# A vision-transformer block on one core: tile 0's patch sums behind four input chunks, K ahead of the softmax sums, and input chunks issued by two engines

### Which function is being tuned?

```python
h = concatenate([cls, einsum('bnd,ed->bne', patches, W) + b], axis=1) + pos_embed
x = layernorm(h)
q, k, v = (einsum('ihm,bpm->bpih', W_Q, x) + b_Q, einsum('ihm,bpm->bpih', W_K, x) + b_K,
           einsum('ihm,bpm->bpih', W_V, x) + b_V)
s = where(tril, einsum('bpih,bqih->bipq', q, k) / sqrt(64), -1e5)
z = einsum('bpih,biqp->bqih', v, softmax(s, axis=-1))
h = h + einsum('idh,bqih->bqd', W_O, z) + b_O
x = layernorm(h)
quantize = lambda W: clip(round(W / (mean(abs(W)) + 1e-5)), -1, 1)
h = h + einsum('bsf,df->bsd', relu(einsum('bsd,fd->bsf', x, quantize(W1)) + b1), quantize(W2)) + b2
```

### What does the change do?

Four chunks, not three, are taken for all tiles before tile 0 is finished. Chunks 1, 3 and 5 are issued by ACT, ahead of its first conversion, and chunks 0, 2 and 4 by SP. ACT converts the last chunk in two pieces. Tile 0 is normalised by DVE from its PSUM bank; the first stage's smaller tasks are put in another order on ACT, DVE and GpSimd, and the value products use other banks. In the head pairs, DVE moves K out of PSUM before it takes the softmax sums; half of the query projection of pair 2 goes ahead of the scores of pair 1; the mean magnitudes and the ternary weights come later. In the feed-forward layer two products change places, and one output product of tile 4 goes ahead of a transpose. The diff, with unchanged lines mostly cut:

```diff
...
 PIECE = DIM + 128
-EARLY = 3
+EARLY = 4
...
         S_BANK, T_BANK, Z_BANK, J_BANK = B[0:2], B[2:4], B[4:6], B[6:8]
-        V_BANK = [(B[5], B[2], B[3], B[4])[n % 4] for n in range(2 * NT)]
-        TOTAL = B[0][:, 40:42]
+        V_BANK = [B[n] for n in (5, 0, 1, 2, 3, 4, 5, 2, 3, 4)]
+        TOTAL = B[5][:, 0:2]
...
         def _(sp):
-            for k in range(KP):
+            for k in range(0, KP, 2):
...
             inverse_root(1, rs0)
+            values_weights_lo(0, 1)
             values_weights_lo(1, 0)
-            inverse_root(2, rs0)
-            values_weights_lo(1, 1)
-            inverse_root(3, rs0)
-            inverse_root(4, rs0)
+            for i in range(2, NT):
+                inverse_root(i, rs0)
...
                                    ALU.subtract).then_inc(wq_ready, 1)
-            pool.wait_ge(shift_ready, NT)
+            pool.wait_ge(shift_ready, NT - 1)
...
                 pool.wait_ge(h_ready, i + 1)
-                pool.wait_ge(xn_done, i + 1)
+                if i:
+                    pool.wait_ge(xn_done, i)
+                else:
+                    pool.wait_ge(xn_first, 1)
...
             for j in range(PAIRS):
+                if j == 0:
+                    pool.wait_ge(ld_wqk, 16)
+                if j == 1:
+                    split_pair(j + 2, j % 2)
                 for h in range(2):
                     differences(j, h)
-                if j < PAIRS - 2:
-                    if j == 0:
-                        pool.wait_ge(ld_wqk, 16)
+                if j < PAIRS - 2 and j != 1:
                     split_pair(j + 2, j % 2)
                 for h in range(2):
                     divided(j, h)
                 if 2 <= j < 6:
                     out_weights_lo(j - 2)
-            for i in range(NT):
+            for i in range(NT - 1):
                 inverse_root(NT + i, rs1)
             t0, t1, _, _ = FFN_CHUNKS[0]
             for f in range(FT):
+                if f == 1:
+                    inverse_root(2 * NT - 1, rs1)
...
                 n = TILES[t][1]
-                act.wait_ge(shift_ready, i + 1)
+                act.wait_ge(shift_ready, i)
...
                 act.activation(xw_hi[:, k, a:b], xw_sb[:, k, a:b], ACT.Copy).then_inc(xwh_done, 1)
+            for k in range(1, KP, 2):
+                act.dma_start(xw_sb[:, k, :], xw[k]).then_inc(ld_xw[k], 16)
             inputs_hi(0, 0, PIECE)
             inputs_hi(0, PIECE, XWC)
-            for k in range(1, KP):
+            for k in range(1, KP - 1):
                 inputs_hi(k, 0, XWC)
+            inputs_hi(KP - 1, 0, PIECE)
+            inputs_hi(KP - 1, PIECE, XWC)
             act.wait_ge(ld_small, 16)
             act.wait_ge(filled, 5)
             act.activation(first[0:FIRST, :], first_sb[:, :], ACT.Copy).then_inc(fh_done, 1)
-            for k in range(KD):
+            def values_weights_hi(k):
                 act.wait_ge(ld_wv[k], 16)
                 act.activation(wv_hi[:, k, :], wv_sb[:, k, :], ACT.Copy).then_inc(wvh_done, 1)
+
+            values_weights_hi(0)
             embedded(0)
+            values_weights_hi(1)
             embedded(1)
-            normalised0(0)
             transposed_hi(act, 0)
-            embedded(2)
             normalised0(1)
             transposed_hi(act, 1)
+            embedded(2)
+            values_out(0)
+            values_out(1)
+            normalised0(2)
             embedded(3)
-            normalised0(2)
-            values_out(0)
+            transposed_hi(act, 2)
             embedded(4)
-            transposed_hi(act, 2)
+            values_out(2)
             normalised0(3)
-            values_out(1)
             normalised0(4)
-            values_out(2)
...
                 act.wait_ge(proj_done, 4 * j + c + 1)
+                if (j, c) == (2, 0):
+                    act.wait_ge(s_done, 4)
...
                               ALU.subtract).then_inc(first_ready, 1)
-            inputs_lo(KP - 1, KP + 1, PIECE, XWC)
+            inputs_lo(KP - 1, KP + 2, PIECE, XWC)
...
                 dve.wait_ge(rstd_ready, i + 1)
-                if i < NT:
+                if i == 0:
+                    dve.wait_ge(h_ready, 1)
+                    dve.tensor_scalar(xn[0:n, t, :], B[0][0:n, 0:DIM], mv[0:n, t, 0:1], w,
+                                      ALU.subtract, ALU.mult).then_inc(xn_first, 1)
+                elif i < NT:
...
             together(variance0(0))
+            together(variance0(1), refine0(0))
+            together(refine0(1))
+            transposed_lo(0)
             values_weights_lo(0, 0)
-            together(variance0(1), refine0(0))
-            values_weights_lo(0, 1)
             together(variance0(2))
-            transposed_lo(0)
-            together(refine0(1))
-            together(refine0(2), variance0(3))
             transposed_lo(1)
-            together(variance0(4), refine0(3))
+            values_weights_lo(1, 1)
+            together(variance0(3), refine0(2))
+            together(variance0(4))
+            transposed_lo(2)
+            together(refine0(3))
             together(refine0(4))
-            transposed_lo(2)
-            sum_of_magnitudes(0)
             transposed_lo(3)
             transposed_lo(4)
+            sum_of_magnitudes(0)
             for h in range(2):
-                dve.wait_ge(h_ready, h + 1)
+                dve.wait_ge(v_ready, h + 2)
                 dve.memset(S_BANK[h][:, :], 0.0).then_inc(zeros_ready, 1)
-            sum_of_magnitudes(1)
...
             keys(0, 1)
-            dve.wait_ge(total_done, 1)
-            dve.tensor_scalar(gate[:, 0:2], TOTAL, 1.0 / (DIM * FF), EPS,
-                              ALU.mult, ALU.add).then_inc(gam_done, 1)
-            dve.wait_ge(gam_done, 1)
-            dve.tensor_scalar(gate[:, 2:4], gate[:, 0:2], -0.5, None, ALU.mult).then_inc(gate_done, 1)
-            dve.wait_ge(gate_done, 1)
-            dve.tensor_scalar(gate[:, 0:2], gate[:, 0:2], 0.5, None, ALU.mult).then_inc(gate_ready, 1)
-            dve.wait_ge(gate_ready, 1)
+            sum_of_magnitudes(1)
+
+            def gates():
+                dve.wait_ge(total_done, 1)
+                dve.tensor_scalar(gate[:, 0:2], TOTAL, 1.0 / (DIM * FF), EPS,
+                                  ALU.mult, ALU.add).then_inc(gam_done, 1)
+                dve.wait_ge(gam_done, 1)
+                dve.tensor_scalar(gate[:, 2:4], gate[:, 0:2], -0.5, None, ALU.mult).then_inc(gate_done, 1)
+                dve.wait_ge(gate_done, 1)
+                dve.tensor_scalar(gate[:, 0:2], gate[:, 0:2], 0.5, None, ALU.mult).then_inc(gate_ready, 1)
+                dve.wait_ge(gate_ready, 1)
             signs = chain(ternary(0), ternary(1))
-            for _ in range(3):
-                next(signs)
...
             for j in range(PAIRS):
+                if j == PAIRS - 1:
+                    attended_lo(j - 2, 0)
                 masked_scores(j, 0)
                 masked_scores(j, 1)
+                if j == PAIRS - 1:
+                    attended_lo(j - 2, 1)
                 largest(j, 0)
                 largest(j, 1)
-                if j >= 2:
+                if 2 <= j < PAIRS - 1:
                     attended_lo(j - 2, 0)
                     attended_lo(j - 2, 1)
-                if j < 2:
-                    next(signs)
                 for h in range(2):
+                    if 0 < j < PAIRS - 1:
+                        keys(j + 1, h)
                     sums(j, h)
                     inverse_sums(j, h)
-                    if 0 < j < PAIRS - 1:
-                        keys(j + 1, h)
                 if j == 0:
                     keys(1, 0)
                     keys(1, 1)
-                if j != 1 and j < 6:
+                    gates()
+                if 2 <= j < 7:
                     next(signs)
-            for j in (PAIRS - 2, PAIRS - 1):
-                attended_lo(j, 0)
-                attended_lo(j, 1)
+            attended_lo(PAIRS - 2, 0)
+            attended_lo(PAIRS - 2, 1)
+            for _ in signs:
+                pass
+            attended_lo(PAIRS - 1, 0)
+            attended_lo(PAIRS - 1, 1)
...
                 if i < NT:
-                    pe.wait_ge(xn_done, i + 1)
+                    pe.wait_ge(xn_done if i else xn_first, i or 1)
...
                 last.then_inc(xt_done, 1)
-            def values(i):
+            def values(i, which=(0, 1, 2), halves=(0, 1)):
+
                 t, n = TILES[i]
-                for half in range(2):
+                for half in halves:
                     at = 2 * i + half
-                    if 1 <= at < 4:
-                        pe.wait_ge(h_ready, at + 2)
-                    elif at >= 4:
-                        pe.wait_ge(v_ready, at - 3)
+                    if 0 in which:
+                        if 1 <= at < 6:
+                            pe.wait_ge(h_ready, at)
+                        elif at >= 6:
+                            pe.wait_ge(v_ready, (1, 4, 5, 6)[at - 6])
```

(55 more changed lines are left out.)

### Where does the old version spend its time?

The page is one execution under the profiler, slowest core; times in us unless marked ns, Lnnn a source line. Parts: engine busy times, 40 slices in busy tenths (PEclk is TensorE's granted clock), DMA queues, the critical chain, the costliest instruction groups (busy, mean ns, idle before and its releaser), DMA issues.

```text
span 120.2 us, 4218 instructions
## 1 busy us (share of the span) xinstructions
PE 114.8 (95%) x1735; PEld 106.2 (88%) x1735; DVE 85.8 (71%) x215; ACT 64.0 (53%) x141; POOL 68.6 (57%) x97
## 2 busy tenths in 40 slices
PE   6989999999999999999999999999999999999990
PEld 6768997789877899999999999999999998999990
DVE  0649987879895898779797979777037898215382
ACT  4368845965035435566666665555230138986740
POOL 6100177399208839799999999646001147899000
PEclk9999999999999999999999999999999999999999
DMA  3899999984556530000000000000000000000014
GB/s 120 262 384 408 423 426 427 421 298 91 121 147 130 134 109 0 5 0 5 5 0 5 5 0 5 5 0 8 0 5 0 0 5 0 0 0 0 5 44 158
DMA packets 3946, 12.52 MB, mean 104 GB/s; under 512 B 914, under 2 KB 1545, under 8 KB 3416
## 3 DMA queue, kind: packets, MB, share of 16 engines
q1 hardware_dynamic: 3730, 11.78, 27.6%
q10 hardware_dynamic: 198, 0.47, 2.0%
HBM read 9.21 MB, written 0.61 MB: 82 GB/s over the span
## 4 chain that ended last, share of the span: by engine, by line
PE 86%; DMA 7%; SPq 2%; DVE 1%; issue 1%; ACT 1%; DVEq 0%
PE bank L942 23%; PE bank L1021 12%; PE bank L857 12%; PE bank L1080 8%; PE bank L1000 7%; PE bank L1065 7%; DMA xw_sb<-in_xw 7%; PE bank L984 5%; PE bank L970 5%; PE bank L823 4%; PE bank L835 2%; SPq L255 2%; ACT xw_hi L441 1%; PE bank L896 1%; DVE xw_lo L577 0%
## 5 line engine op out<-in xcount | busy, mean ns | idle before, releaser
L315 POOL TENSOR_TENSOR rs<-ve,power 128x1 f32<-128x1 f32 (+1 forms) x10 | 6.2, 621 | 27.1 <-DVE ve L607 27.1
L942 PE MATMUL bank<-xn_hi,wqk_hi 128*128 128x296 f32 x64 | 20.4, 319 | 0.0
L942 PE MATMUL bank<-xn_lo,wqk_hi 128*128 128x296 f32 x64 | 19.1, 299 | 0.0
L942 PE MATMUL bank<-xn_hi,wqk_lo 128*128 128x296 f32 x64 | 19.1, 299 | 0.0
L354 POOL TENSOR_TENSOR SM<-SM,top 128x296 f32<-128x296 f32 x16 | 12.0, 770 | 10.5 <-DVE top L733 10.5
L479 ACT ACTIVATE qk<-bank,cols 128x296 f32<-128x296 f32 x16 | 8.1, 508 | 10.5 <-PE bank L942 10.5
L359 POOL TENSOR_TENSOR probs<-probs,rinv 128x296 f32<-128x296 f32 x16 | 12.6, 806 | 1.6 <-DVE rinv L744 1.6
L942 PEld LDWEIGHTS bank<-xn_hi,wqk_hi 128*128 128x128 f32 x64 | 12.0, 188 | 0.6
L857 PE MATMUL bank<-wv_split,xn_hi 128*128 128x512 f32 (+1 forms) x40 | 12.5, 407 | 0.0
L942 PEld LDWEIGHTS bank<-xn_lo,wqk_hi 128*128 128x128 f32 x64 | 12.1, 189 | 0.1
L942 PEld LDWEIGHTS bank<-xn_hi,wqk_lo 128*128 128x128 f32 x64 | 12.0, 188 | 0.0
(11 more groups left out here) (90 smaller groups left out, 330.2 us busy)
## 6 DMA issues: line engine op xcount, KB each, us to landing
xw_sb<-in_xw SPq DMA_DIRECT2D x6, 424.0 KB, 6.3
w_sb<-in_w SPq DMA_DIRECT2D x2, 1024.0 KB, 10.9
wqk_sb<-in_wqk SPq DMA_DIRECT2D x1, 1536.0 KB, 15.3
Vc<-Vt SPq DMA_DIRECT2D x11, 128.0 KB
wv_sb<-in_wv SPq DMA_DIRECT2D x2, 512.0 KB, 7.0
wo_sb<-in_wo SPq DMA_DIRECT2D x1, 1024.0 KB, 18.0
wqk_sb<-in_wqk SPq DMA_DIRECT2D x1, 512.0 KB, 8.1
out<-late SPq DMA_DIRECT2D x4, 128.0 KB, 1.7
```

What stands on the lines that cost most here:

```text
L942: last = mm(J_BANK[half][:, 0:HALF], a[:, w], b[:, k, tok], start=(m == 0), stop=(m == len(terms) - 1))
```

### What were the times without the change?

| what | value |
|---|---|
| time, median of 3 runs | 121.92 us (121.7 to 122.21) |
| profiled execution: time, span | 122.2 us, 120.2 us |
| PE busy | 114.8 us (95%) |
| PEld busy (weight loads, beside PE) | 106.2 us (88%) |
| DVE busy | 85.8 us (71%) |
| POOL busy | 68.6 us (57%) |
| ACT busy | 64.0 us (53%) |
| mean granted TensorE clock | 0.999 of full |
| chain that ended last | PE 86%, DMA 7%, SP's queue 2%, DVE 1%, ACT 1% |

### Did it help?

The kernel now needs 2.9% more time.

The changed kernel takes 125.39 us (median of 4 runs, 124.86 to 125.59) against 121.81 us for the kernel before on the same chip: ratio 1.0292, 95% interval [1.0237, 1.0346]. It is 3.6 us slower. The profiled execution took 124.86 us, with a span of 123.1 us; PE is busy 115.7 us (94%), and the granted clock is 1.00 as before.

What follows compares the result with a forecast made beforehand. TensorE is hardly ever idle from about 12.6 to 117 us, so its gapless start and the few later gaps set the end. 121.92 - 0.4 (first stage) - 0.5 (head pairs) - 0.2 (issue) = 120.8 us, range 119.6 to 122.0.

Steps and rivals of the forecast that it cites:

- 0.2 us gained: Input loading: two issuing queues hand over all chunks 1.2 us sooner; first lands later, last somewhat sooner; 0.2 us gained.
- strongest way to slower: Input loading: chunks 0 and 1 land together, over 1 us later than chunk 0 before; TensorE never recovers; 122.8 us.
- 0.4 us net: First stage: chunk 3's products for tiles 1 to 4 fill about 0.7 us of gaps, less 0.3 us new wait.
- a new wait in tile 0's normalisation: First stage: fewer products cover tile 0's normalisation, though DVE does it straight from PSUM; 0.3 us lost.
- K in front of the softmax sums: Head pairs: with six projection products ahead of the second scores, removes the 41.47 us stretch and smaller ones; 0.5 us gained.
- The wait at 41.47 us: Head pairs: a stretch of 0.54 us on the chain of the kernel before, which the change should remove.
- the moved work at nothing: Last head pairs: the moved sign work fits DVE's free time; no gain or loss counted.

### Why was the prediction wrong?

Forecast was 120.8 us, a gain of 1.1 us; measured was 125.39 us, 3.6 us slower than the kernel before.

**The main cause is the issue by two engines.** The forecast counted it as 0.2 us gained, since the last chunk lands sooner. The landings came as foreseen: chunk 0 was converted from 5.00 us in place of 3.85 us, and the last chunk's conversion ended about 1 us sooner. But the price was read from the wrong end. With SP issuing all six chunks and everything else as changed, the kernel took 123.67 us in place of 125.39: 1.7 us of the 3.6 us. The same issue put alone into the kernel before cost 1.0 us (122.69 us). The forecast named the late first chunk as its strongest way to slower, at 122.8 us, with a chance of 0.12 for any slower outcome; that is close to what this part alone does in the old kernel.

**The step that failed there is the 0.2 us gained, which gave a later first chunk no price.** TensorE's warm-up products end at about 4.5 us. With chunk 0 converted 1.15 us later TensorE stood idle for 1.10 us and then took the products of chunk 0 some 0.21 us apart, not 0.12. That is its 1.2 GHz level. In the kernel before the fast level was there at chunk 0's first weight load (0.19 us long, in the changed kernel 0.29 us); in the changed kernel it came only at 8.9 us. With four more warm-up products in the gap, and the two-queue issue and the late chunk left as they were, the kernel took 123.62 us, as fast as with one queue. So this cost of the issue is the gap and the slow products behind it, and hardly the landing itself. How long TensorE stays slow is not set by its work alone: with the longer warm-up and no gap it became fast at about 7.3 us in the execution traced with two queues, and at about 4.1 us in one with SP issuing all, after the same work. The Trainium skill's page "TensorE: Matmul & The Clock Gate", section "Part 1: The HAM clock gate", has the array slow by default, with activity releasing it; the trace agrees, with 0.21 and 0.12 us for the same product.

**Why chunk 0 lands late** is less firmly shown. ACT had been free for 1.50 us when chunk 0 landed, so it was the transfer. Chunks 0 and 1 were both issued at 0.8 us, on two queues, and landed together, at 5.0 and 5.2 us; with one queue ACT began chunk 0 at 3.85 us and chunk 1 only at 6.13 us. The Trainium skill's page "DMA: Bandwidth & Descriptors", section "Queues, rings and completion order", lets each transfer engine take the queues in turn, packet by packet; the trace agrees, with the two landings 0.2 us apart. A kernel with half of each chunk on each queue does not confirm it: there chunk 0's halves stand first in both queues, and it still landed only at 5.1 us. Its half transfers were slower altogether (the last landed at 13.2 us, in the changed kernel at 9.6 us), and ACT's six issues took 4.08 us and put its table load behind them (126.15 us).

**Tile 0 behind four chunks: the gain was real, and most of it was given back.** The forecast had 0.4 us net, after 0.3 us for a new wait in tile 0's normalisation. With SP issuing all and the inverse root put back, the values began at 17.21 us, before at 18.37 us; but the first projection began at 27.79 us, before at 27.95 us (27.36 us in the kernel with SP issuing all alone, whose first stage is the same). So 0.2 to 0.6 us were left there. That is the size of the forecast, by luck, for other items add up to it: the forecast overlooked DVE's split of the value weights, for which TensorE waited 0.7 us. The split took 1.80 us, beside two such splits that GpSimd made back to back. Moved ahead of them it took 0.68 us, but then tile 0's normalised values came late and TensorE waited 0.4 us for those; the time stayed at 122.75 us.

**K in front of the softmax sums: right about the wait, wrong about its worth.** Forecast was 0.5 us gained. The wait at 41.47 us did go. But the inverses of the sums then come later, and so do GpSimd's probabilities, for which TensorE waited 0.3 us near the last pairs. With SP issuing all and the inverse root back, putting the sums in front again gave 122.93 us against 122.78 us: no difference.

**The moved inverse root was not in the sum at all.** The last tile's second inverse root was put behind a difference that waits for ACT; TensorE waited 0.56 us for the normalised tile. With SP issuing all and the root back the ratio to the kernel before went from 1.0146 to 1.0097, about 0.6 us. The intervals of the two overlap; that the wait is gone from the trace supports it more firmly.

**What stays open** is about 1.2 us. With SP issuing all and the root back the kernel was still at 1.0097 of before (in two groups of times, near 122.3 and 123.3 us), and neither the early split, nor a longer warm-up, nor putting the late orders back took that away (1.0078, 1.0097, 1.0073). The last of these, in which only the first stage, the mean magnitudes and the ternary weights stay changed, points to the two latter. Its first projection began at 27.95 us, as in the kernel before, and the 0.8 us by which its span is longer came behind that, about 0.5 us of it in two head pairs between 55 and 67 us. These took 6.15 and 6.19 us, before 5.95 and 5.93 us. Just ahead of them DVE works on the moved ternary weights, for 1.28 and 1.21 us, where in the kernel before its pieces of that work took 0.74 and 0.99 us. The forecast put the moved work at nothing, as fitting DVE's free time in the last pairs; it begins in the third of the eight pairs. That this work is the rest of the loss is argued from two traces and not shown: no run put the magnitudes and the ternary weights back alone.

### What carries over to other kernels?

When a warm-up keeps TensorE going until the first data arrive, its length and the first transfer are one thing: whatever delays the first transfer must lengthen the warm-up. Ask of a second issuing queue what it does to the first transfer that is waited for, not to the last. And when a task is moved within an engine's order, look at what stands in front of it in its new place and at which engine then runs beside it: the inverse root and the value split each opened a new wait of TensorE (0.56 and 0.7 us) there.

### What did the runs show of the hardware that was not expected?

- In the changed kernel the granted clock read 1.00 while products of 256 columns stood 0.21 us apart. The trace's record of the clock begins only at 8.90 us there, where the products become fast, and what lies ahead of it reads 1.00. In the kernel with half chunks on both queues a later fall, from 8.0 to 11.4 us, does read 0.50. At the start of a kernel the level is read from durations.
- DVE's difference of two arrays in SBUF (128 x 512) took 1.80 us beside GpSimd's two differences and 0.68 us ahead of them. The Trainium skill's page "SBUF — State Buffer", section "Who interferes with whom", has a DVE instruction with two SBUF inputs contend with a GpSimd instruction that reads SBUF; the trace agrees.
- Issues cost the issuing engine's own start: with three on ACT its table load began at 2.21 us, with six at 4.92 us, and with none at 0.80 us.
